# A graph attention layer on one core: identity transposes ahead of x, the first mask between the blocks of x, row factors later, and two more quarters of products on POOL

## The chip, the core and the metric

The kernel runs on one core of a Trainium2 chip. The metric is the device time of one execution in microseconds. Engines are named as the profile names them: PE (TensorE matmuls and transposes), PEld (its weight loads), DVE (VectorE), ACT (ScalarE), POOL (GpSimd), SP (SyncE, which only issues DMAs here).

## What is computed

One graph attention layer over N = 8192 nodes with 128 features, a residual and a layer norm. `adj` is an 8192 x 8192 matrix of int32, 268 MB, of which few entries are 1.

```python
Wh = x @ W                                       # 8192 x 128
e = (Wh @ a1)[:, None] + (Wh @ a2)[None, :]
e = where(e > 0, e, 0.2 * e)
e = where(adj > 0, e, -9e15)
h = elu(softmax(e, axis=1) @ Wh)
out = layernorm(x + h)
```

Because `e` is a sum of a row term s and a column term t, its exponential is a product: exp(s)·exp(t) where s + t > 0, and exp(0.2 s)·exp(0.2 t) elsewhere. So the kernel never forms an 8192 x 8192 matrix of floats. It forms two 0/1 masks, "edge and positive side" and "edge and negative side", and multiplies them on PE with two sets of column values: Wh (and a column of ones) scaled by exp(t), and by exp(0.2 t).

## The kernel before, in words

**Tiling.** The rows are split into 16 groups of 512 (`NG`), each of 4 blocks of 128 rows. A group runs over 16 *slabs* (`SLABS`); a slab is 512 columns of adj for the group's 512 rows, 1 MB, loaded by two DMAs of 512 KB. Slabs are numbered n = 0 to 255 through all groups. Four slabs fit in the ring `slab` (`RING`).

**What happens to a slab n**, in steps that the change and the prediction name:
1. ACT turns int32 into bytes 0 or 1: `normalize(n)`, line 494, tile `mask`.
2. DVE packs two slabs into one word tile: `pack(n)`, lines 755 (even n) and 759, 762 (odd n).
3. PE transposes the packed pair (line 1109, tile `psT`), for pairs 0 to 15; later pairs go by a transposing DMA.
4. DVE and ACT each compare half of the slab's columns, s against −t: `compare`, DVE line 768, ACT line 538, tile `x_sign`.
5. DVE joins mask and sign: `split(n)`, line 781, gives the positive side, and `rest(n)`, line 789, the negative side. Line 789 is what PE waits for.
6. PE multiplies: `products`, lines 1118, 1121 and 1124, into `acc` (and from group 2 on `psT`).

**The column values** `V` (tile `values`) are made once, in group 0, quarter by quarter (16 quarters, m = 0 to 15, one ahead of each slab's products). A value is kept as a high and a low fp16 part. For quarters 1 to 13 (`WIDE_Q`) POOL multiplies Wh with q1 and q2 (line 386, one instruction each), ACT casts the product to the high part (line 523, two instructions) and DVE subtracts for the low part (line 719, two instructions). For quarters 0, 14 and 15 ACT makes the high part straight from Wh by 8 small instructions (line 527) and DVE the low part by 8 small ones (line 722). The product of quarter m lies in the room of V's quarter m + 2, so 14 and 15 have no such room.

**The prologue.** SP loads x in 16 blocks of 256 KB, with slab 0 behind block 9, then slabs 1 to 3. ACT loads W and a. PE waits for both of these (`pe.wait_ge(w_in_landed, 32)`), transposes W, and then for each block g: `turn_x(g)` (4 fp32 transposes, line 1049), ACT copies the result out (line 468), `project_x(g-1)` (line 1059), and DVE and ACT each copy half of the result to `wh` (lines 674 and 474); DVE reduces it for a largest value (line 680). Behind the 16 blocks stand the column maxima (lines 686 to 705), the exponentials q1 and q2 (ACT, lines 504 and 505), their scaling (line 710), and the row factors: z08, zmin, zmax (DVE, lines 732, 737, 738), alpha and beta (ACT, lines 511, 512), which are only used when group 0 is evacuated. The flag `narrow` (line 742) picks the fast path; SP reads it before it issues slabs 4 and later.

**SP's queue in the prologue**, in order: the x blocks with slab 0, slabs 1 to 3, the store of s as lines (line 337), the broadcast load of `s_row` for groups 1 to 15 (line 340, 3840 KB), the read of `narrow`, and slab 4 (line 322), slab 5 and so on, slab n + 4 after `mask_ready` n + 1.

**Order in group 0 on DVE**, for slab m: compare for slab m + 1, pack of slab m + 2, low values of quarter m, split, rest. On ACT: high values of quarter m, compare for slab m, normalize of slab m + 2. Behind group 0 ACT copies the sums out (`evacuate`, lines 557, 558) and DVE combines them (line 798) before PE may start them again.

## Time and profile before

| | us |
|---|---|
| median of 3 runs | 1005.62 |
| the three runs | 1000.68, 1005.62, 1005.74 |
| the profiled execution, its own time | 1001.91 |
| its span in the trace | 1000.1 |
| PE busy | 965.9 (97%) |
| DVE busy | 924.6 (92%) |
| ACT busy | 887.9 (89%) |
| POOL busy | 202.4 (20%) |

All times in the rows below are from the start of the span. The launch lies around the span (1001.91 against 1000.1). The two halves of the story are the shares of each engine by stretch, and the waits where one engine has nothing to do; a busy share near 100% on an engine means little until one knows which stretch it is from.

### The profile page before, as it was taken

The numbers are of one execution on the slowest core, as the hardware profiler recorded it, in microseconds if no ns is written. First come the engines' busy times: TensorE is split into PE (matmuls) and PEld (weight loads), VectorE is DVE, ScalarE is ACT, GpSimd is POOL, SyncE is SP. The second block draws the span as 40 slices with busy tenths as digits, with TensorE's granted clock in tenths as the row PEclk, the third lists the DMA queues.
The fourth block names the chain that finished last, engine by engine and source line by source line (L and its number), as shares of the span: only waits on it lengthen the run. The fifth ranks groups of instructions, "written<-read, shape, count | busy, mean of one in ns | idle before, by whom it ended". The sixth has DMA issues, their size and how long they took to land.

```text
span 1000.1 us, 24012 instructions
## 1 busy us (share of the span) xinstructions
PE 965.9 (97%) x9098; PEld 850.9 (85%) x9098; DVE 924.6 (92%) x2379; ACT 887.9 (89%) x1038; POOL 202.4 (20%) x210
## 2 busy tenths in 40 slices
PE   7899779999999999999999999999999999999996
PEld 7798779988888888888888888888888888888885
DVE  5999888799999999999999999999998989999996
ACT  5899999799998999989998998999998988999861
POOL 0244021021311212021221302131131203112131
PEclk9999989999999999999999999999999999999998
DMA  9787799999999999999999999999999999999910
GB/s 293 274 318 245 260 330 342 281 340 323 297 304 301 345 328 326 318 290 351 333 320 317 328 309 327 348 310 321 334 307 319 322 302 311 331 346 321 320 31 27
DMA packets 226341, 301.34 MB, mean 301 GB/s; under 512 B 70256, under 2 KB 95024, under 8 KB 226096
## 3 DMA queue, kind: packets, MB, share of 16 engines
q10 hardware_dynamic: 142992, 251.49, 80.5%
q1 hardware_dynamic: 83232, 48.29, 18.2%
q8 instruction: 73, 1.20, 0.5%
q14 instruction: 44, 0.36, 0.1%
HBM read 280.82 MB, written 4.23 MB: 285 GB/s over the span
## 4 chain that ended last, share of the span: by engine, by line
PE 64%; DMA 12%; DVE 11%; ACT 7%; issue 3%; ACTq 2%; POOL 0%; DVEq 0%; SPq 0%; POOLq 0%
PE acc L1118 30%; PE psT L1121 28%; DMA slabs<-in_adj_dram 11%; ACT mask L494 3%; PE acc L1124 3%; DVE x_sign L768 3%; ACT x_sign L538 3%; ACTq L322 2%; PE acc L1059 1%; DVE shared L781 1%; DVE shared L789 1%; DVE values L719 1%; PE psT L1049 1%; DVE scratch L781 1%; DVE shared L759 0%
## 5 line engine op out<-in xcount | busy, mean ns | idle before, releaser
L1118 PE MATMUL acc<-values,shared 128*128 128x258 f16 x3840 | 858.7, 272 | 4.7 <-DVE scratch L803 2.7
L1121 PE MATMUL psT<-values,shared 128*128 128x258 f16 x3584 | 797.7, 273 | 0.0
L494 ACT ACTIVATE mask<-slabs 128x2048 uint8<-128x2048 int32 x256 | 487.3, 1905 | 53.0 <-DMA slabs<-in_adj_dram 29.4
L1118 PEld LDWEIGHTS acc<-values,shared 128*128 128x128 fp8e4 x3840 | 376.7, 98 | 56.9 <-issue 4.3
L1121 PEld LDWEIGHTS psT<-values,shared 128*128 128x128 fp8e4 x3584 | 343.3, 96 | 52.7
L538 ACT ACTIVATE x_sign<-s_row,steep_t 128x512 uint8<-128x512 f32 x512 | 338.8, 711 | 6.6 <-DVE shared L781 5.3
L768 DVE TENSOR_SCALAR x_sign<-s_row,neg_t 128x512 uint8<-128x512 f32 x512 | 248.9, 527 | 0.0
L789 DVE SCALAR_TENSOR_TENSOR shared<-shared 128x256 int32<-128x256 int32 x448 | 205.8, 500 | 0.0
L781 DVE SCALAR_TENSOR_TENSOR shared<-shared,x_sign 128x256 int32<-128x256 int32 x448 | 186.2, 456 | 4.8 <-issue 2.1
L421 POOL TENSOR_TENSOR scratch<-mean_wh,empty 128x512 f32<-128x512 f32 x15 | 18.4, 1229 | 391.7 <-DVE rden L819 391.7
L762 DVE SCALAR_TENSOR_TENSOR shared<-mask,shared 128x256 int32<-128x256 int32 x118 | 66.8, 566 | 4.1
L1118 PE MATMUL acc<-values,scratch 128*128 128x258 f16 x256 | 60.8, 277 | 8.3 <-DVE scratch L789 8.2
L1124 PE MATMUL acc<-values,shared 128*128 128x129 f16 x512 | 61.0, 225 | 0.0
L1124 PE MATMUL acc<-values,scratch 128*128 128x129 f16 x512 | 61.0, 224 | 0.0
L759 DVE SCALAR_TENSOR_TENSOR shared<-mask,shared 128x256 int32<-128x256 int32 x118 | 60.6, 514 | 0.0
L1124 PEld LDWEIGHTS acc<-values,shared 128*128 128x128 fp8e4 x512 | 51.1, 100 | 3.9
L1124 PEld LDWEIGHTS acc<-values,scratch 128*128 128x128 fp8e4 x512 | 50.7, 99 | 3.8
L427 POOL TENSOR_TENSOR scratch<-scratch,numbers 128x512 f32<-128x512 f32 x15 | 19.3, 1288 | 164.5 <-ACT scratch L566 164.5
L755 DVE SCALAR_TENSOR_TENSOR shared<-mask 128x256 int32<-128x256 int32 x118 | 49.9, 423 | 0.0
L798 DVE SCALAR_TENSOR_TENSOR scratch<-acc,alpha,scratch 128x129 f32<-128x129 f32 x60 | 20.7, 347 | 28.6 <-ACT rest_part L558 28.3
L386 POOL TENSOR_TENSOR values<-shared,q 128x516 f32<-128x516 f32 x26 | 27.6, 1081 | 66.7 <-DVE q L710 32.9
L1118 PEld LDWEIGHTS acc<-values,scratch 128*128 128x128 fp8e4 x256 | 25.6, 100 | 9.3 <-issue 9.3
(121 smaller groups left out, 536.4 us busy)
## 6 DMA issues: line engine op xcount, KB each, us to landing
slabs<-in_adj_dram ACTq DMA_DIRECT2D x464, 512.0 KB, 8.8
slabs<-in_adj_dram SPq DMA_DIRECT2D x48, 512.0 KB, 5.6
values<-in_x_dram SPq DMA_DIRECT2D x16, 256.0 KB, 5.6
scratch<-in_x_dram ACTq DMA_DIRECT2D x16, 256.0 KB, 8.2
s_row<-s_line SPq DMA_DIRECT2D x1, 3840.0 KB, 11.9
out_dram<-scratch ACTq DMA_DIRECT2D x15, 256.0 KB, 11.3
shared<-shared SPq DMA_TRANSPOSE x112, 8.5
out_dram<-scratch SPq DMA_DIRECT2D x4, 64.0 KB, 1.5
```

The source lines that it names most:

```text
L386: nc.gpsimd.tensor_tensor(prod, wh[:, cs, 0:C1], q[:, cs].unsqueeze(2).broadcast_to([P, SC, C1]), ALU.mult).then_inc(prod_ready, 1)
L494: nc.scalar.activation(mask[n % MB], slab[n % RING], ACT.Sign).then_inc(mask_ready, 1)
L538: ins = nc.scalar.activation(above[m % IB][:, c * GROUP:(c + 1) * GROUP], s_row[:, g * GROUP:(g + 1) * GROUP], ACT.Relu, bias=steep_t[:, m ...
L755: nc.vector.scalar_tensor_tensor(pair, high, 1, low, ALU.logical_shift_left, ALU.bitwise_or).then_inc(pack_ready, 1)
L759: nc.vector.scalar_tensor_tensor(pair, low, 2, pair, ALU.logical_shift_left, ALU.bitwise_or).then_inc(join_step, 1)
L762: nc.vector.scalar_tensor_tensor(pair, high, 3, pair, ALU.logical_shift_left, ALU.bitwise_or).then_inc(pack_ready, 1)
L768: ins = nc.vector.tensor_scalar(above[m % IB][:, c * GROUP:(c + 1) * GROUP], s_row[:, g * GROUP:(g + 1) * GROUP], neg_t[:, c0 + c:c0 + c + ...
L781: nc.vector.scalar_tensor_tensor(sides(pos_words(g, n % PB))[:, q], turned_mask(n), SIDE_BITS[n % 2][q], sides(above_words[n % IB])[:, q], ...
L789: ins = nc.vector.scalar_tensor_tensor(sides(neg_words(g, n % PB))[:, q], turned_mask(n), SIDE_BITS[n % 2][q], sides(pos_words(g, n % PB)) ...
L1118: ins = mm(acc[r][:, 0:2 * C1], pos[:, at:at + P], values_of[:, 0:2, :], start=start, stop=stop and apart, skip_group_check=True)
L1121: return mm(neg_acc[r][:, 0:2 * C1], neg[:, at:at + P], values_of[:, 2:4, :], start=start, stop=stop, skip_group_check=True)
L1124: ins = mm(acc[r][:, 2 * C1:3 * C1], neg[:, at:at + P], values_of[:, k, :], start=False, stop=stop and k == 3, skip_group_check=True)
```

## The change

It has five parts. (1) PE runs 10 transposes of the identity as soon as POOL has made it, and takes `turn_x(0)` ahead of the transpose of W; W and a have a semaphore each. (2) The mask of slab 0 is made by ACT in two halves, behind blocks 8 and 11 of x; DVE compares for slab 0 behind block 11 and packs slab 0 behind block 13, so normalize(0), compare(0) and pack(0) are gone from behind the blocks, and `normalize(1)` and ACT's own compare for slab 0 move up. (3) The row factors move: DVE makes z08, zmin and zmax behind rest(0), ACT makes alpha and beta in slab 3. (4) In group 0 DVE's split(0) and rest(0) stand ahead of its compare for slab 1. (5) `WIDE_Q` is extended to quarters 14 and 15; the products of 14 lie in the tile of the turned x blocks (now one tile `x_turned`), and that of 15's first half in `rest_part`; the second half of 15 stays as it was.

```diff
+    WARM = 10
+    EARLY = 1
...
+        x_turned = sb("x_turned", [P, 2 * SC * C1], F32)
+        rest_words = sb("rest_part", [P, RB * C1], F32)
...
         def prods(m):
-            return [v_words[:, (m + 2) * QW + k * SC * C1:(m + 2) * QW + (k + 1) * SC * C1]
-                    .rearrange("p (c w) -> p c w", w=C1) for k in range(2)]
+            room = (v_words[:, (m + 2) * QW:(m + 3) * QW] if m + 2 < VQ else
+                    x_turned[:, :] if m + 2 == VQ else rest_words[:, :]
+                    ).rearrange("p (k c w) -> p k c w", c=SC, w=C1)
+            return [room[:, k] for k in range(room.shape[1])]
...
-        WIDE_Q = range(1, VQ - 2)
+        WIDE_Q = range(1, VQ)
...
         @block.scalar
...
+            def half_sign(n, q):
+
+                if q == 0:
+                    act.wait_ge(slab_landed[n], 32)
+                ins = nc.scalar.activation(mask[n][:, q], slab[n][:, q], ACT.Sign)
+                if q == 1:
+                    ins.then_inc(mask_ready, 1)
...
                 keep_wh(g - 1)
+                if g == 9:
+                    half_sign(0, 0)
+                if g == 12:
+                    half_sign(0, 1)
...
-            normalize(0)
+            normalize(1)
             act.wait_ge(bias_ready, 2)
             nc.scalar.activation(q1[:, :], neg_t[:, :], ACT.Exp, bias=stat[:, T_NEG], scale=-1.0).then_inc(q_ready, 1)
             nc.scalar.activation(q2[:, :], neg_t[:, :], ACT.Exp, bias=stat[:, T_NEG_LEAK], scale=-LEAK).then_inc(q_ready, 1)
-            normalize(1)
...
+            compare(0, 0, 0)
...
             high_values(0)
...
                     if first and m:
                         high_values(m)
-                    elif first:
+                    if first and m == 3:
                         factors()
...
-                    compare(g, m, g * SLABS + m)
+                    if not first or m:
+                        compare(g, m, g * SLABS + m)
...
         @block.vector
...
             for g in range(NG):
                 keep_wh(g)
                 largest_wh(g)
+                if g == 3:
+                    dve.wait_ge(wh_dve, 1)
+                    dve.wait_ge(wh_act, 1)
+                    link(nc.vector.tensor_scalar(neg_t[:, 0:EARLY * SC], wh[:, 0:EARLY * SC, D], -1.0, None, ALU.mult))
+                if g == 11:
+                    dve.wait_ge(srow_copied, 1)
+                    compare(0, 0, 0)
+                if g == 13:
+                    pack(0)
...
-                    if not first:
+                    if not first or m == 0:
                         split(g, n)
+                    if first and m == 0:
+                        rest(g, n)
+                        row_factors()
                     if m + 1 < SLABS:
                         compare(g, (m + 1) * SC, m + 1)
...
-            for m in range(AHEAD):
-                pack(m)
-            compare(0, 0, 0)
+            pack(1)
             low_values(0)
...
         @block.tensor
         def _(pe):
             mm = nc.tensor.matmul
-            pe.wait_ge(w_in_landed, 32)
+            pe.wait_ge(consts_ready, 1)
+            for _ in range(WARM):
+                nc.tensor.transpose(psT[3][:, 0:P], ident[:, :], ident[:, :])
             pe.wait_ge(consts_ready, 3)
...
+            turn_x(0)
+            pe.wait_ge(w_in_landed, 16)
             nc.tensor.transpose(p_wh[0][0][:, 0:D], w_in[:, 0:D], ident[:, :]).then_inc(wt_ready, 1)
-            turn_x(0)
+            pe.wait_ge(a_in_landed, 16)
             pe.wait_ge(wt_copied, 1)
```

**The order on DVE, from the write of `narrow` to the first compare of group 0.** In these rows a line number is that of the program the row is from, then stand the operation, the tile written and the tiles read. Before, the packs of slabs 0 and 1 and the compare for slab 0 stand behind `narrow`, and the compare for slab 1 ahead of split(0):

```order
L742 CAST narrow<-stat 128x1
L755 SCALAR_TENSOR_TENSOR packed<-mask 128x256
L759 SCALAR_TENSOR_TENSOR packed<-mask,packed 128x256
L762 SCALAR_TENSOR_TENSOR packed<-mask,packed 128x256
L768 TENSOR_SCALAR x_sign<-s_row,neg_t 128x512 x2
L722 SCALAR_TENSOR_TENSOR values<-shared,q,values 128x129 x8
L317 TENSOR_LOAD narrow
L317 ISA x2
L1015 COMPARE_AND_BRANCH
L768 TENSOR_SCALAR x_sign<-s_row,neg_t 128x512 x2
L755 SCALAR_TENSOR_TENSOR packed<-mask 128x256
L781 SCALAR_TENSOR_TENSOR scratch<-psT,x_sign 128x4x64 x2
```

The same place of the changed program (its lines 814 and 822 are split and rest, 792 to 796 the row factors):

```order
L802 CAST narrow<-stat 128x1
L706 SCALAR_TENSOR_TENSOR packed<-mask,packed 128x256
L709 SCALAR_TENSOR_TENSOR packed<-mask,packed 128x256
L781 SCALAR_TENSOR_TENSOR values<-shared,q,values 128x129 x8
L327 TENSOR_LOAD narrow
L327 ISA x2
L1049 COMPARE_AND_BRANCH
L814 SCALAR_TENSOR_TENSOR scratch<-psT,x_sign 128x4x64 x2
L822 SCALAR_TENSOR_TENSOR scratch<-psT,scratch 128x4x64 x2
L792 TENSOR_SCALAR z<-shared,stat 128x64
L795 TENSOR_SCALAR zmin<-z 128x64
L796 TENSOR_SCALAR zmax<-z 128x64
```

One pack and one compare are gone from behind `narrow`, split and rest of slab 0 have moved ahead of the compare for slab 1, and the row factors stand behind them.

**The order on ACT, from the copy of the lines of s to the first compares.** Before:

```order
L487 COPY s_lines<-acc 64x128
L494 ACTIVATE mask<-slabs 128x2x2x512
L504 ACTIVATE q<-neg_t,stat 128x64
L505 ACTIVATE q<-neg_t,stat 128x64
L494 ACTIVATE mask<-slabs 128x2x2x512
L527 ACTIVATE values<-shared,q 128x129 x8
L317 TENSOR_LOAD narrow
L317 ISA x2
L633 COMPARE_AND_BRANCH
L511 ACTIVATE alpha<-zmin 128x64
L512 ACTIVATE beta<-zmax 128x64
L538 ACTIVATE x_sign<-s_row,steep_t 128x512 x2
```

The changed program at that place (its line 516 is the mask, 534 the compare, 561 the small high values, 558 a cast):

```order
L509 COPY s_lines<-acc 64x128
L516 ACTIVATE mask<-slabs 128x2x2x512
L526 ACTIVATE q<-neg_t,stat 128x64
L527 ACTIVATE q<-neg_t,stat 128x64
L534 ACTIVATE x_sign<-s_row,steep_t 128x512 x2
L561 ACTIVATE values<-shared,q 128x129 x8
L327 TENSOR_LOAD narrow
L327 ISA x2
L656 COMPARE_AND_BRANCH
L516 ACTIVATE mask<-slabs 128x2x2x512
L558 CAST values<-values 128x4x129 x2
```

One whole mask is gone (it stands in two halves among the x blocks), the compare for slab 0 has moved ahead of the high values of quarter 0, and alpha and beta are gone from here.

**The order on ACT in slabs 13 to 15 of group 0.** Before, quarters 14 and 15 are 8 small instructions each:

```order
L523 CAST values<-values 128x4x129 x2
L538 ACTIVATE x_sign<-s_row,steep_t 128x512 x2
L494 ACTIVATE mask<-slabs 128x2x2x512
L527 ACTIVATE values<-shared,q 128x129 x8
L538 ACTIVATE x_sign<-s_row,steep_t 128x512 x2
L494 ACTIVATE mask<-slabs 128x2x2x512
L527 ACTIVATE values<-shared,q 128x129 x8
```

and in the changed program:

```order
L558 CAST values<-values 128x4x129 x2
L534 ACTIVATE x_sign<-s_row,steep_t 128x512 x2
L516 ACTIVATE mask<-slabs 128x2x2x512
L558 CAST values<-x_turned 128x4x129 x2
L534 ACTIVATE x_sign<-s_row,steep_t 128x512 x2
L516 ACTIVATE mask<-slabs 128x2x2x512
L558 CAST values<-rest_part 128x4x129
L561 ACTIVATE values<-shared,q 128x129 x4
```

Eight small instructions have become two casts in quarter 14, and one cast with four small ones in quarter 15; DVE's low values change in the same way. POOL has three more products in group 0, and nothing moves on SP.

## Rows read from the trace of the kernel before

**Rows 1.** Busy time by stretch: us, engines with counts, PEclk, DMA share, GB/s.

```profile
60.00:70.00 10.00, 10.00 (x127) 9.53 (x125) 9.96 (x22) 9.30 (x12) 4.10 (x4) 1.00 0.83 295
110.00:120.00 10.00, 7.36 (x96) 6.63 (x93) 9.21 (x29) 10.00 (x11) 0.00 (x0) 1.00 0.78 259
200.00:600.00 400.00, 399.21 (x3587) 346.87 (x3586) 382.67 (x981) 370.64 (x414) 79.48 (x78) 1.00 1.08 321
```

**Rows 2.** PE in group 1: start, us, instructions, [idle before <-releaser].

```profile
121.17 0.27 PE L1118 MATMUL acc<-values,shared 128*128 128x258 f16 x1 [2.04 <-DVE scratch L798]
...
139.19 0.40 PE L1109 MATMUL psT<-ident_h,shared 128*128 128x128 f16 x4 [2.74 <-DVE shared L762]
```

**Rows 3.** SP's issue of s_row, its landing time, slab 4 in the chain.

```profile
34.33 0.35 SPq L340 DMA_DIRECT2D s_row<-s_line  x1
...
s_row<-s_line SPq DMA_DIRECT2D x1, 3840.0 KB, 11.9
...
39.02 10.11 DMA slabs<-in_adj_dram
```

**Rows 4.** ACT in order of time: a block of x, the mask of slab 4.

```profile
14.65 0.38 ACT L474 COPY shared<-acc 128x260 f32<-128x260 f32 x1 [0.31 <-PE acc L1059]
15.08 0.59 ACT L468 COPY x_t<-psT 128x512 f32<-128x512 f32 x1
...
49.16 1.91 ACT L494 ACTIVATE mask<-slabs 128x2048 uint8<-128x2048 int32 x1 [0.95 <-DMA slabs<-in_adj_dram]
```

**Rows 5.** DVE in order of time: a block of x, behind the blocks, pack(4).

```profile
15.98 0.43 DVE L674 COPY shared<-acc 128x260 f32<-128x260 f32 x1 [0.17 <-PE acc L1059]
...
35.03 1.10 DVE L732 TENSOR_SCALAR z<-shared,stat 128x64 f32<-128x64 f32 x1
...
37.31 0.15 DVE L742 CAST narrow<-stat 128x1 int32<-128x1 f32 x1
...
38.75 0.88 DVE L768 TENSOR_SCALAR x_sign<-s_row,neg_t 128x512 uint8<-128x512 f32 x2
...
51.10 0.42 DVE L755 SCALAR_TENSOR_TENSOR packed<-mask 128x256 int32<-128x256 int32 x1 [0.23 <-ACT mask L494]
```

**Rows 6.** PE in order of time: its start, and up to the first product.

```profile
5.08 0.47 PE L1072 MATMUL acc<-ident,w_in 128*128 128x128 f32 x1 [5.08 <-DMA a_in<-in_L_gnn_a_dram]
...
6.48 1.09 PE L1049 MATMUL psT<-ident,values 128*128 128x128 f32 x4
7.37 1.94 PE L1059 MATMUL acc<-w_in,x_t 128*128 128x130 f32 x8
...
11.35 0.60 PE L1068 MATMUL psT<-ident,shared 128*128 128x128 f32 x4
...
39.22 0.39 PE L1109 MATMUL psT<-ident_h,packed 128*128 128x128 f16 x4
...
44.33 0.27 PE L1118 MATMUL acc<-values,scratch 128*128 128x258 f16 x1 [3.28 <-DVE scratch L789]
```

**Rows 7.** The identity on POOL; issue to landing of x block 0.

```profile
1.34 0.29 POOL L375 TENSOR_SCALAR_AFFINE_SELECT ident<-ident 128x128 f32<-128x128 f32 x1 [0.25 <-POOL ident L373]
...
values<-in_x_dram SPq DMA_DIRECT2D x1, 256.0 KB, 3.4
```

**Rows 8.** The end of group 0 in order of time: ACT, then DVE.

```profile
95.44 0.63 ACT L523 CAST values<-values 128x516 f16<-128x516 f32 x1 [0.20 <-POOL values L386]
...
99.95 2.44 ACT L527 ACTIVATE values<-shared,q 128x129 f16<-128x129 f32 x8
...
95.47 1.56 DVE L768 TENSOR_SCALAR x_sign<-s_row,neg_t 128x512 uint8<-128x512 f32 x2
...
97.29 1.29 DVE L719 TENSOR_TENSOR values<-values 128x516 f16<-128x516 f32 x2
...
105.46 0.42 DVE L755 SCALAR_TENSOR_TENSOR packed<-mask 128x256 int32<-128x256 int32 x1 [0.64 <-ACT mask L494]
105.80 2.19 DVE L722 SCALAR_TENSOR_TENSOR values<-shared,q,values 128x129 f16<-128x129 f32 x8
```

More of the change, by code:

```diff
@@ L126, in gat_kernel @@
         above_words = [x_sign[:, :].bitcast(I32)[:, k * W4:(k + 1) * W4] for k in range(IB)]
-        x_t = [sb(f"x_t{k}", [P, GROUP], F32) for k in range(2)]
+        x_t = [x_turned[:, k * GROUP:(k + 1) * GROUP] for k in range(2)]
         q1 = sb("q1", [P, NC], F32)
@@ L264, in gat_kernel @@
         z_ready = sem("z_ready")
+        z_step = sem("z_step")
         q_ready = sem("q_ready")
@@ L544, in _, with factors, high_values @@
             act.wait_ge(steep_ready, 1)
+            compare(0, 0, 0)
+            def factors():
+                act.wait_ge(z_ready, 2)
+                nc.scalar.activation(alpha[:, :], zmin[:, :], ACT.Exp).then_inc(q_ready, 1)
+                nc.scalar.activation(beta[:, :], zmax[:, :], ACT.Exp, scale=-1.0).then_inc(q_ready, 1)
+            def high_values(m):
+                if m == 0:
+                    act.wait_ge(qs_ready, 4)
+                if m - 2 in WIDE_Q:
+                    act.wait_ge(low_parts, m - 1)
+                for k, q in enumerate((q1, q2)):
+                    if m in WIDE_Q and k < len(prods(m)):
+                        act.wait_ge(prod_ready, 2 * (m - WIDE_Q[0]) + k + 1)
+                        ins = nc.scalar.copy(V[:, m * SC:(m + 1) * SC, 2 * k, :], prods(m)[k])
+                    else:
+                        for c in range(m * SC, (m + 1) * SC):
+                            ins = nc.scalar.activation(V[:, c, 2 * k, :], wh[:, c, 0:C1], ACT.Copy, scale=q[:, c:c + 1])
+                    ins.then_inc(high_act, 1)
+            act.wait_ge(xt_ready, NG)
+            high_values(0)
             def evacuate(g):
@@ L735, in _ @@
-            dve.wait_ge(dve_step, chained[0])
-            nc.vector.tensor_scalar(stat[:, NARROW_F], stat[:, RANGE], NARROW, None, ALU.is_le).then_inc(dve_step, 1)
-            nc.vector.tensor_scalar(zmin[:, :], z08[:, :], 0.0, None, ALU.min).then_inc(z_ready, 1)
-            nc.vector.tensor_scalar(zmax[:, :], z08[:, :], 0.0, None, ALU.max).then_inc(z_ready, 1)
-            nc.vector.tensor_scalar(stat[:, TO_MEAN], stat[:, WH_INV], 1.0 / N, None, ALU.mult).then_inc(dve_step, 1)
-            chained[0] += 2
@@ new lines, in _ @@
+            for g in range(NG):
+                keep_wh(g)
+                largest_wh(g)
+                if g == 3:
[7 more added lines that the diff above has]
+                    pack(0)
@@ new lines, in _, with low_values @@
+            dve.wait_ge(qs_ready, 4)
+            def low_values(m):
+                cs = slice(m * SC, (m + 1) * SC)
+                for k, q in enumerate((q1, q2)):
+                    dve.wait_ge(high_act, 2 * m + k + 1)
+                    if m in WIDE_Q and k < len(prods(m)):
+                        ins = nc.vector.tensor_tensor(V[:, cs, 2 * k + 1, :], prods(m)[k], V[:, cs, 2 * k, :], ALU.subtract)
+                    else:
+                        for c in range(m * SC, (m + 1) * SC):
+                            ins = nc.vector.scalar_tensor_tensor(V[:, c, 2 * k + 1, :], wh[:, c, 0:C1], q[:, c:c + 1],
+                                                                 V[:, c, 2 * k, :], ALU.mult, ALU.subtract)
+                ins.then_inc(low_parts, 1)
@@ new lines, in take_mean, with row_factors @@
+            def take_mean():
+                dve.wait_ge(wt_ready, 3)
+                nc.vector.tensor_scalar(mean_wh[:, :], p_mean, stat[:, TO_MEAN], None, ALU.mult).then_inc(mean_taken, 1)
+            def row_factors():
+                nc.vector.tensor_scalar(z08[:, :], wh[:, :, D + 1], stat[:, T_MAX], 1.0 - LEAK, ALU.add,
+                                        ALU.mult).then_inc(z_step, 1)
+                dve.wait_ge(z_step, 1)
+                nc.vector.tensor_scalar(zmin[:, :], z08[:, :], 0.0, None, ALU.min).then_inc(z_ready, 1)
+                nc.vector.tensor_scalar(zmax[:, :], z08[:, :], 0.0, None, ALU.max).then_inc(z_ready, 1)
@@ L847, in group @@
                         pack(i)
-                    if first:
-                        if m:
-                            low_values(m)
+                    if first and m:
+                        low_values(m)
                         split(g, n)
-                    rest(g, n)
+                    if not first or m:
+                        rest(g, n)
                     if first and m == SLABS - 1:
```

121 lines of the change are left out of this document (42 added, 79 removed).

## The prediction

> **What bounds the kernel now.** I read the stretches first. From 200 to 600 us PE is busy 399.21 of 400 us [rows 1]: there the time is PE's work, and the change touches none of it. So it can only pay by letting PE reach that state earlier, and I look for the chain that decides when. In group 0, at 60 to 70 us, PE reads 10.00 of 10 us but DVE 9.96 too; at 110 to 120 us PE has only 7.36, and ACT 10.00 [rows 1]. PE's own waits in group 1 are for DVE: 2.04 us ahead of 121.17 for the combine of group 0's sums, 2.74 us ahead of 139.19 for a pack [rows 2]. After that PE is full. So the chain from the x blocks through DVE and ACT to about 140 us sets the end, and a microsecond saved on PE alone in group 0 is worth nothing.
>
> Where does that chain hang? In its early part on slab 4. SP issues the broadcast of s_row at 34.33, which lands after 11.9 us, at 46.2; the second half of slab 4 is issued at 39.02 and takes 10.11 us, to 49.13 [rows 3]. ACT waits 0.95 us for it and masks it from 49.16 [rows 4]; DVE waits 0.23 us for that mask at 51.10 [rows 5]. From there to its next wait for ACT at 105.46 DVE is full, 9.96 of 10 us [rows 1].
>
> **The change part by part.**
>
> *PE's start.* PE begins at 5.08, released by a, the last of two small loads [rows 6]. x block 0 was issued at 0.75 as SP's first DMA and lands after 3.4 us, at about 4.15 [rows 7]. Now turn_x(0) begins there. The chain W transposed, copied by DVE, multiplied with a, then turn_x(1) and project_x(0), was filled by turn_x(0) before (0.85 us); now it has a hole there. W's transpose comes at 5.05, the small product at about 5.9 for 6.40 before. So this order alone gives 0.5 us.
>
> The 10 transposes of the identity can begin when POOL's select has ended, at 1.63 [rows 7]. Four transposes took 1.09 us at 6.48 and 0.60 at 11.35 [rows 6], some 0.21 us each (start to start) early on; ten fill 1.7 to 3.9, before x is there, so they displace nothing. What they may buy is the clock: the granted clock reads 1.00 in every stretch here, but these rows show PE at the lower of its levels (1.2 GHz) until about 11 us and at 2.4 GHz behind, having worked since 5.08. project_x(0), turn_x(2) and project_x(1) stand between 7.37 and the turn of s at 11.35 [rows 6], and all but the last bit of them ran at the lower level. If the rise comes 3.4 us earlier because work began 3.4 us earlier (1.7 for 5.08), it falls into project_x(0), about 3.1 us of that stretch halve, and I get 0.5 + 1.5 = **2.0 us** at the turn of s. Bounds: 0.5 if the identity does nothing for the clock, 3.0 if the rise comes before turn_x(1).
>
> A rule of the Trainium skill speaks against this (TensorE: Matmul & The Clock Gate, Part 4: PE-mode transpose): a transpose does not count as PE being busy in the way a matmul does, so it would not bring the full clock. By the rule the term is 0.5, by the row-based reading 2.0. The trace does not separate them: its first long run of real matmuls starts at 7.37, before the rise as well.
>
> *Work put between the x blocks.* A block takes PE 1.33 us. ACT is idle 0.31 us in a block, and its copy of a turned block (0.59 us at 15.08) ends at 15.67, and the projection that needs it starts 0.54 us behind that, once PE is through with the next turn. Half a mask is half of 1.91 [rows 4], 0.95 us as an estimate. It stands ahead of such a copy, so PE is late by 0.95 − 0.54 = 0.4 us, twice: **−0.8 us**. From below, 0 if PE's queue rides over it; from above, 1.9 if nothing does. On DVE the compare is 0.88 us for its two instructions and the pack 0.42 [rows 5], 1.2 us of engine time with overlaps; DVE is idle 0.17 us a block [rows 5] and gets 0.4 more when PE is late. About 0.2 of it is left at the last block: **−0.2 us** (bounds 0 and 1.1). Four values of −t at block 3 are one small instruction in that idle time: nothing, and 0.3 us if uncovered.
>
> So everything behind the blocks, s_row's load with it, comes earlier by 2.0 − 1.0 = **1.0 us** (−2.4 to 3.0 with the bounds of both).
>
> *Behind the blocks.* ACT saves one whole mask, 1.8 us. DVE saves z08 (1.10 us while POOL multiplies [rows 5]), zmin, zmax, one pack and one compare; `narrow` comes some 1.8 us earlier than 37.31 [rows 5] in addition. DVE's low values of quarter 0 then end at about 38.7, but the transposes of pair 0 stand on PE behind 28 matmuls of the mean and end at 39.6 [rows 6], so split(0) waits for PE. The first product moves from 44.33 [rows 6] to about 41.1, less the 1.0: a shift of over 4 us that is plain to see and mostly worthless, for slab 4 is next. SP issues it behind s_row. s_row's 3840 KB took 11.9 us, 3.1 us for 1000 KB; slab 4's 1024 KB were complete 2.9 us behind it, though its issue came 7 us before s_row had landed [rows 3]. That is the rate of a queue worked off in order, and s_row is not made earlier by `narrow`. It is a little faster than s_row alone, so some of slab 4 was under way beside it, and I allow **0.3 us**. Bounds: 0 if the queue is strictly in order, 1.8 if slab 4 lands as much earlier as it is issued. ACT will stand at slab 4's mask some 3 us instead of 0.95, and DVE behind it.
>
> The row factors (0.2 to 1.1 us each on DVE, two exponentials on ACT of together 0.4) move into that same wait: nothing. Without it, about 0.6 us.
>
> *Quarters 14 and 15.* ACT: 8 instructions of together 2.44 us become two casts of 0.63 [rows 8], of which they hold the engine 1.1 us: −1.3, and half of that for quarter 15. DVE: 2.19 us become 1.29 [rows 8], −0.9 and −0.45, and its waits for ACT's masks (0.64 at 105.46 [rows 8] and as much in the next slab, 1.3 in all) go, for ACT is early. Against it, a compare beside POOL's products costs 1.56 us [rows 8] where it costs 0.88 alone [rows 5]: one of the two compares is hit. DVE: 0.9 + 0.45 + 1.3 − 0.7 = 1.95. ACT: 1.3 + 0.65, less 0.3 for a product that POOL has not ready, 1.65. PE's wait at 121.17 ends with DVE's combine of block 0, which stands behind DVE's own work, and block 3's copy on ACT is not needed until 2.7 us later: **1.9 us** (bounds 0.6, if both compares are hit and half of the waits stay, and 2.6, if none is hit).
>
> From 121 us on all engines hang on each other, and the gain passes on until PE is full.
>
> **The sum.** 1.0 + 0.3 + 1.9 = 3.2 us. On the profiled execution, 1001.91 (span 1000.1 and 1.8 around it), that is 998.7. This execution is 3.7 below the median of 1005.62; the four known are 1000.68, 1001.91, 1005.62 and 1005.74, mean 1003.5. I forecast **1000.3**, which is that mean less 3.2; its own range is 996.5 to 1003.5, because the runs of this one kernel already lie 5 us apart. A measurement of this kernel tells about 0.5% (5 us) from no change.
>
> **The rivals.**
> - *Slab 4 follows `narrow`.* The DMA halves overlap with s_row instead of queueing. For it: slab 4's last bytes came a little faster than s_row's. Against: they came behind all of s_row. 1.0 + 1.8 + 1.9 = 4.7 us, 1003.5 − 4.7 = 998.8. Chance 0.15. The Trainium skill (DMA: Bandwidth & Descriptors, Queues, rings and completion order) says that each DMA engine consumes descriptors in ring order, which is the 0.3 case; the landings agree.
> - *The identity buys no clock.* 0.5 instead of 2.0: 3.2 − 1.5 = 1.7 us, 1001.8. For it: before, the rise came behind the first projections; against: PE was at work from 5.08, mostly with transposes, and the projections had run 3.5 us when it came. Chance 0.22. (The Trainium skill's page TensorE: Matmul & The Clock Gate, in its Part 4, would have it so.)
> - *Quarters 14 and 15 give nothing* since DVE and POOL hold each other up: at 0.6 for 1.9 it is 1.0 + 0.3 + 0.6 = 1.9 us in sum, 1001.6. Chance 0.10.
> - *The x blocks pay for it all: slower.* ACT's half masks are not ridden over (1.9) and DVE's compare and pack stay at the end (1.1), with a start gain of 0.5: 0.5 − 3.0 + 0.3 + 1.9 = −0.3, 1003.8; it decides once the blocks lose over 2.7 us with that start. A half mask that also makes the later blocks late by ACT's missing 0.3 us each would cost up to 6 × 0.3 more, 1005.6. For it: ACT has only 0.31 us a block to catch up. Against: 0.54 us of slack in front of each projection. Chance 0.10.
>
> My forecast has 0.43. The line of 0.5% below the median of before is 1000.6. The forecast lies on it, slab 4's rival below it, the other three above, and the runs scatter by more than these differences: half of 0.43, most of 0.15 and some 0.08 of the rest make 0.40 for faster by over 0.5%; 0.07 for slower by as much, all from the last rival and the scatter; 0.53 within. The range that holds 8 in 10 reaches down to the slab 4 rival and the clock's upper bound on the lower runs (1001.9 − 4.7 − 1.0 = 996) and up to little gain on the median (1005.6 − 0.5): 996 to 1005.
>
> **What would show it.** PE's first real block at about 4.2 and four transposes at 0.60 us by about 8; project_x 0.4 us late at blocks 10 and 13; SP's issue of s_row at about 33.3; the first product near 40; ACT waiting some 3 us for slab 4, landed about 1.3 us earlier; the combine's release of PE at about 118 for 121.17, and the wait for a pack at about 136 for 139.19. I am wrong if slab 4 comes much earlier than s_row does, if PE is still slow at 10 us, or if the half masks push whole blocks.

## The result: a little slower, where a little faster was forecast

| | before | changed |
|---|---|---|
| median, us (20 executions each) | 1002.55 (1000.18 to 1010.2) | 1007.97 (1003.45 to 1013.55) |
| ratio of the means, 95% interval | 1 | 1.0049 [1.0031, 1.0067] |
| profiled execution, us (its span) | 1001.91 (1000.1) | 1013.55 (1011.7) |

The time lies above the range of the forecast. The profiled execution of the changed kernel is its slowest, 5.6 us over its median, so its trace shows the loss larger than it usually is. A trace is one execution. Two programs that are the same up to slab 32 (before and e5 of the experiments, the changed kernel and e6) begin slab 24 at 149.00 and 148.14, and at 149.34 and 148.05, so times of the front are good to about 1 us.

PE of the changed kernel at its start, in order of time (start, us, instruction, [idle before <-releaser]); [rows 6] answer to it:

```profile
1.69 2.40 PE L1077 MATMUL psT<-ident 128*128 128x128 f32 x10 [1.69 <-POOL ident L385]
4.22 1.08 PE L1085 MATMUL psT<-ident,values 128*128 128x128 f32 x4
5.10 0.42 PE L1110 MATMUL acc<-ident,w_in 128*128 128x128 f32 x1
6.00 0.56 PE L1113 MATMUL psT<-a_in,w_t 128*128 128x2 f32 x2 [0.47 <-DVE w_t L688]
...
7.30 1.94 PE L1095 MATMUL acc<-w_in,x_turned 128*128 128x130 f32 x8
...
9.89 1.86 PE L1095 MATMUL acc<-w_in,x_turned 128*128 128x130 f32 x8
11.58 0.60 PE L1104 MATMUL psT<-ident,shared 128*128 128x128 f32 x4
...
42.39 0.27 PE L1156 MATMUL acc<-values,scratch 128*128 128x258 f16 x1 [0.75 <-DVE scratch L822]
```

The ten transposes of the identity stand where they were expected and displace nothing. But the projection at 9.89 still takes 1.86 us for eight products, which is the lower level, and the turn of s comes at 11.58, for 11.35 before. The first product is 1.94 us earlier, where over 4 were forecast.

ACT at the first half mask and at slab 4, then SP and DVE, in order of time ([rows 3, 4, 5] answer):

```profile
21.54 0.38 ACT L492 COPY shared<-acc 128x260 f32<-128x260 f32 x1 [0.31 <-PE acc L1095]
21.81 1.06 ACT L484 ACTIVATE mask<-slabs 128x1024 uint8<-128x1024 int32 x1
22.77 0.58 ACT L478 COPY x_turned<-psT 128x512 f32<-128x512 f32 x1
...
50.91 1.91 ACT L516 ACTIVATE mask<-slabs 128x2048 uint8<-128x2048 int32 x1 [4.11 <-DMA slabs<-in_adj_dram]
...
34.79 0.35 SPq L350 DMA_DIRECT2D s_row<-s_line  x1
37.59 2.59 SPq L332 DMA_DIRECT2D slabs<-in_adj_dram  x4
...
52.86 0.42 DVE L702 SCALAR_TENSOR_TENSOR packed<-mask 128x256 int32<-128x256 int32 x1 [2.87 <-ACT mask L516]
```

The slabs' loads are issued from 37.59, and ACT stands 4.11 us for slab 4, which it masks at 50.91 for 49.16. DVE's pack follows at 52.86 for 51.10: 1.76 us late. The quarters 14 and 15 give that back. DVE's first step of slab 16, changed and before:

```profile
115.27 0.74 DVE L814 SCALAR_TENSOR_TENSOR shared<-psT,x_sign 128x256 int32<-128x256 int32 x2
```

```profile
115.32 0.74 DVE L781 SCALAR_TENSOR_TENSOR shared<-psT,x_sign 128x256 int32<-128x256 int32 x2
```

PE of the changed kernel in group 1, and DVE's first step of slab 24, changed and before:

```profile
121.31 0.27 PE L1156 MATMUL acc<-values,shared 128*128 128x258 f16 x1 [2.22 <-DVE scratch L831]
...
139.32 0.40 PE L1147 MATMUL psT<-ident_h,shared 128*128 128x128 f16 x4 [2.73 <-DVE shared L709]
```

```profile
149.34 0.42 DVE L814 SCALAR_TENSOR_TENSOR shared<-psT,x_sign 128x256 int32<-128x256 int32 x1 [2.58 <-PE acc L1162]
```

```profile
149.00 0.42 DVE L781 SCALAR_TENSOR_TENSOR shared<-psT,x_sign 128x256 int32<-128x256 int32 x1 [2.37 <-PE acc L1124]
```

At 150 us, where PE becomes full, the changed kernel is 0.34 us late. At the end it is 11.6 us late. So the loss lies in the part of which the forecast said that the change touches none of it. Stretches of the changed kernel, and below them one of before, columns as in [rows 1]:

```profile
200.00:600.00 400.00, 397.45 (x3570) 345.20 (x3569) 381.30 (x978) 368.71 (x412) 78.27 (x76) 1.00 1.07 319
```

```profile
150.00:980.00 830.00, 819.89 (x7502) 713.55 (x7500) 777.36 (x1986) 751.55 (x839) 161.67 (x156) 1.00 1.05 310
```

```profile
150.00:980.00 830.00, 827.31 (x7598) 721.75 (x7596) 786.74 (x2013) 752.05 (x840) 164.99 (x160) 1.00 1.04 311
```

PE stands idle for 10.1 us of these 830, for 2.7 before; 9.0 of the 10.1 lie between 550 and 950 us. How it comes to stand shows at a change of groups. The rows are in order of time, at the largest of its waits:

```profile
763.15 1.91 ACT L516 ACTIVATE mask<-slabs 128x2048 uint8<-128x2048 int32 x1 [1.96 <-DMA slabs<-in_adj_dram]
...
766.92 1.91 ACT L516 ACTIVATE mask<-slabs 128x2048 uint8<-128x2048 int32 x1 [0.64 <-DMA slabs<-in_adj_dram]
...
768.74 0.35 ACT L579 ACTIVATE scratch<-psT,beta 128x129 f32<-128x129 f32 x1
768.99 0.36 ACT L580 ACTIVATE rest_part<-acc,alpha 128x129 f32<-128x129 f32 x1
...
769.38 0.35 DVE L831 SCALAR_TENSOR_TENSOR scratch<-acc,alpha,scratch 128x129 f32<-128x129 f32 x1 [3.89 <-ACT rest_part L580]
...
770.27 0.37 PE L1156 MATMUL acc<-values,shared 128*128 128x258 f16 x1 [3.56 <-DVE scratch L836]
```

ACT works its queue in order. It waits 1.96 and 0.64 us for two slabs that will be used 25 to 30 us later. Behind these masks stand the copies that drain the finished group's sums; DVE's combine waits 3.89 us for them, and PE, which needs the same banks for the next group, 3.56. While PE waits the clock falls: the granted clock read 1.00 at 765 to 769 us and 0.52 at 769 to 776. In these 7 us PE is busy for 5.7 and gets through 27 instructions, where before it gets through 65 in 7.0, so by an estimate from these rows the lower level costs 2.8 us. With the 7.4 us of idle time that came in addition that is 10.2 of the 11.3 us that the trace loses behind slab 24. The waits between 150 and 980 us, in total, times, longest, first before and then changed:

```profile
ACT mask L494 <- DMA slabs<-in_adj_dram: 28.5, 44, 2.8
...
PE acc L1118 <- DVE scratch L803: 2.7, 5, 0.8
```

```profile
ACT mask L516 <- DMA slabs<-in_adj_dram: 36.5, 46, 2.3
...
PE acc L1156 <- DVE scratch L836: 9.7, 7, 3.6
```

### The profile page after: what moved, and what is told of

It reads as the page before. It is cut to its first block, busy times and chain, and to the rows that moved or that the text cites. A ratio compares the mean times of both kernels' runs of the same rounds, so it can differ in the third digit from the quotient of the medians.

```text
span 1011.7 us, 24024 instructions
## 1 busy us (share of the span) xinstructions
PE 973.0 (96%) x9108; PEld 854.2 (84%) x9108; DVE 924.4 (91%) x2371; ACT 885.4 (88%) x1030; POOL 204.7 (20%) x213
## 4 chain that ended last, share of the span: by engine, by line
PE 51%; DMA 17%; DVE 16%; ACT 8%; issue 5%; ACTq 2%; DVEq 0%; POOL 0%; SPq 0%; POOLq 0%
PE acc L1156 24%; PE psT L1159 22%; DMA slabs<-in_adj_dram 15%; DVE x_sign L715 4%; ACT mask L516 3%; ACT x_sign L534 3%; PE acc L1162 3%; DVE shared L814 3%; DVE shared L822 2%; ACTq L332 2%; DMA shared<-shared 2%; DVE values L778 1%; PE acc L1095 1%; DVE shared L706 1%; DVE scratch L814 1%
## 5 line engine op out<-in xcount | busy, mean ns | idle before, releaser
L715 DVE TENSOR_SCALAR x_sign<-s_row,neg_t 128x512 uint8<-128x512 f32 x512 | 255.1, 539 | 0.0
L822 DVE SCALAR_TENSOR_TENSOR shared<-shared 128x256 int32<-128x256 int32 x448 | 199.1, 485 | 0.0
L814 DVE SCALAR_TENSOR_TENSOR shared<-shared,x_sign 128x256 int32<-128x256 int32 x448 | 183.4, 450 | 10.7 <-DMA shared<-shared 6.0
L709 DVE SCALAR_TENSOR_TENSOR shared<-mask,shared 128x256 int32<-128x256 int32 x118 | 66.5, 564 | 4.1
L706 DVE SCALAR_TENSOR_TENSOR shared<-mask,shared 128x256 int32<-128x256 int32 x118 | 64.5, 546 | 0.0
L1162 PEld LDWEIGHTS acc<-values,scratch 128*128 128x128 fp8e4 x512 | 50.7, 99 | 3.8
L443 POOL TENSOR_TENSOR veps<-mv,numbers 128x4 f32<-128x4 f32 x15 | 4.1, 273 | 146.0 <-DVE mv L861 146.0
## 6 DMA issues: line engine op xcount, KB each, us to landing
s_row<-s_line SPq DMA_DIRECT2D x1, 3840.0 KB, 11.5
out_dram<-scratch ACTq DMA_DIRECT2D x15, 256.0 KB, 11.6
```

What stands on the lines that cost most here:

```text
L706: nc.vector.scalar_tensor_tensor(pair, low, 2, pair, ALU.logical_shift_left, ALU.bitwise_or).then_inc(join_step, 1)
L709: nc.vector.scalar_tensor_tensor(pair, high, 3, pair, ALU.logical_shift_left, ALU.bitwise_or).then_inc(pack_ready, 1)
L715: ins = nc.vector.tensor_scalar(above[m % IB][:, c * GROUP:(c + 1) * GROUP], s_row[:, g * GROUP:(g + 1) * GROUP], neg_t[:, c0 + c:c0 + c + ...
L814: nc.vector.scalar_tensor_tensor(sides(pos_words(g, n % PB))[:, q], turned_mask(n), SIDE_BITS[n % 2][q], sides(above_words[n % IB])[:, q], ...
L822: ins = nc.vector.scalar_tensor_tensor(sides(neg_words(g, n % PB))[:, q], turned_mask(n), SIDE_BITS[n % 2][q], sides(pos_words(g, n % PB)) ...
L1162: ins = mm(acc[r][:, 2 * C1:3 * C1], neg[:, at:at + P], values_of[:, k, :], start=False, stop=stop and k == 3, skip_group_check=True)
```

## Experiments

Ratios are of the means, to the kernel before on the same chip, with their 95% intervals; its median there stood between 1001.72 and 1002.55. Twelve executions of a kernel unless noted. "At slab 24" is where DVE begins that slab (149.00 before), the entry of the part in which PE is full; it is read from one execution each, and differences of 1 us in it mean little.

**The parts that the diff separates.** `e1_layout`: before, with the tiles placed as in the changed kernel. `e3_wide`: that, and POOL's products for quarters 14 and half of 15. `e2_front`: the changed kernel without these products and with before's tiles.

The edit of e2 against the changed kernel, but for the tiles, which go back to their places of before; e1 and e3 are built on before and have the tiles `x_turned` and `rest_words` of the diff above, e3 with `range(1, VQ)` as well:

```diff
-        WIDE_Q = range(1, VQ)
+        WIDE_Q = range(1, VQ - 2)
```

> The kernel before, with the tiles of the changed kernel: the turned x blocks and rest_part lie behind the tile shared, so that x_sign and scratch lie 6208 and 2112 bytes further on. No instruction is added, removed or moved. Theory A (the loss comes from the new places of x_sign and scratch in the memory, which the engines and the transfers share from group 1 to the end): 0.4 to 0.6% slower, about 1007.5 for 1002.5, and ACT's waits for slabs from 150 to 980 us near 36 us as in the changed kernel, where they are 28.5 before. Theory B (the loss is brought by the front edits: another meeting of transfers and engines): no change, ratio 1.000, waits near 28. Theory C (quarters 14 and 15): no change.

> The kernel before with quarters 14 and half of 15 on POOL alone, which needs the new tiles. In the trace rest(15) should end some 1.7 us earlier than before and PE be full 1.4 to 1.7 us earlier. If that is all: ratio 0.9985 (theory B). Theory A (layout): 1.0040 less 0.0015, about 1.003. Theory C (the new products themselves disturb later groups, as their rooms x_turned and rest_part are in use late): 1.004 to 1.006, where e1 shows no change.

> The changed kernel without quarters 14 and 15 on POOL and with every tile where it lies before: identity transposes, turn_x(0) ahead, half masks, compare and pack between the x blocks, row factors later. The traces give its own price directly: slab 4 masked 1.75 us later than before (50.91 for 49.16), so 1.8 us slower, ratio 1.0018, if nothing else is behind the loss (theory A, where the layout brings the rest). Theory B (front edits bring all of the loss): ratio 1.005 to 1.007, since the 1.7 us that quarters 14 and 15 give back are missing too. Theory C: 1.0018.

Measured: e1 1004.73, ratio 1.0024 [1.0004, 1.0045]; e3 1004.07, 1.0009 [0.9985, 1.0033]; e2 1008.69, 1.0065 [1.0043, 1.0086] (6 executions). So the front edits carry the loss. For the new places alone e1 lies between the two forecasts; e11, below, has them too and stands at 1.001, so they are at most a small part of the loss. The products do what they should: from slab 8 to slab 16 DVE takes 33.4 us in e3 (79.58 to 112.95) and in the changed kernel (81.92 to 115.27), and 35.1 in e1 and before (80.17 to 115.32), which makes 1.8 us. e3 enters slab 24 at 147.12, 1.9 us early, but nothing of it is seen in its mean.

**Slab 4 ahead of the broadcast.** `e4_slab4_first`: the changed kernel, with SP issuing slab 4 as soon as slab 0 is masked, ahead of s_line and s_row.

```diff
+            sp.wait_ge(mask_ready, 1)
+            load_slab(sp, RING)
             sp.wait_ge(lines_ready, 1)
```

> The changed kernel with one more edit: SP issues slab 4 as soon as the second half mask of slab 0 is made (about 27 us), ahead of the store of s and of the broadcast of s_row, instead of behind them. If slab 4 stands in SP's queue behind s_row (my reading): ACT's wait of 4.11 us for it goes, DVE's 2.87 us too, DVE is ahead by up to 2.9 us at pack(4), and the time falls by 2 to 3 us against the changed kernel, 1005.5 for 1008. Rival: slab 5 and slab 6 behind s_row take the wait over one slab later, and under 1 us is gained. Rival: what the prologue gains is not carried through groups 1 to 15, and nothing is gained though PE is full 2.5 us earlier.

Measured: 1003.61, 1.0034 [1.0008, 1.006]. ACT no longer waits for slab 4 and masks it at 45.64 for 50.91; slab 24 comes at 147.03. So slab 4 is not late when it does not stand behind s_row in SP's queue. Of the 2.3 us at slab 24 the ratios have 1.5 (1.0034 for the changed kernel's 1.0049), and their intervals overlap.

**Fewer bytes of slabs.** `e5_light_before` and `e6_light_after` leave out 6% of them, a quarter of every fourth slab from slab 32 on, so that the masks of these slabs are partly those of an earlier slab:

```diff
+                h = 1 if n >= 32 and n % 4 == 3 and q == 1 else 2
-                eng.dma_start(slab[k][:, q, :, :], adj_pairs[:, 2 * g + q, :, m * SC * P:(m + 1) * SC * P]
+                eng.dma_start(slab[k][:, q, 0:h, :], adj_pairs[:, 2 * g + q, 0:h, m * SC * P:(m + 1) * SC * P]
```

> Kernel before, but from slab 32 on every fourth slab is loaded by three quarters (6 % of the slabs' bytes left out, so the masks of these slabs are partly those of an earlier slab). Its trace had ACT wait 28.5 us in all for slabs, the PE full, and the DMA engines busy throughout. Theory D (late slabs cost the steady part what it loses): ACT's waits for slabs fall under 12 us, the PE waits almost nothing for the sums to be drained, 998 to 1001 us, 1 to 4 us under before, with less scatter between executions. Theory E (the PE alone sets the pace, the transfers are covered): no change within 0.1 %, 1002.3.

> The changed kernel with the same loads left out. Theory D: what it lost between 150 and 980 us (some 11 us in its profiled execution, 5 us in the medians) is gone; it ends within 1 us of the light version of before, 998 to 1001, and its waits of the PE for drained sums fall from 9.7 us to under 3. Theory E (something else of the changed order, not the slabs, costs it): it stays 5 us above the light version of before, about 1007.

Measured: 998.33 (996.39 to 1001.57, 11 executions) and 998.33 (995.89 to 999.68), ratios 0.9962 [0.9946, 0.9978] and 0.9964 [0.9949, 0.9979]. The whole difference of 5.4 us is gone, and most of the scatter. The waits of the light version of the changed kernel, 150 to 980 us:

```profile
ACT mask L517 <- DMA slabs<-in_adj_dram: 6.7, 11, 1.1
...
PE acc L1157 <- DVE scratch L837: 0.8, 2, 0.5
```

36.5 and 9.7 us have become 6.7 and 0.8 (in e5 28.5 and 2.7 have become 13.6 and 2.6). That the steady part's loss goes through late slabs is shown for these two kernels. It holds for the identity too: e6 has it and e5 has not, and they are level. The total of ACT's waits does not rank kernels, though: e12, below, is the fastest with all its bytes and has 33.0 us of them. What counts is where they fall, ahead of the copies at a change of groups or elsewhere. For before, PE's time alone is not the bound that [rows 1] suggest: it has 4 us to give as well.

**Which front edit.** `e7_plain_blocks` puts slab 0's mask, compares and pack back behind the blocks of x. `e8_old_start` leaves out the identity and has W ahead of block 0. `e11_no_identity` leaves out the identity alone (`WARM = 0`). The edit of e7 on ACT; on DVE the work at blocks 3, 11 and 13 goes in the same way:

```diff
-                if g == 9:
-                    half_sign(0, 0)
-                if g == 12:
-                    half_sign(0, 1)
```

> The changed kernel with slab 0's mask, its compares and its pack back where before has them, behind the last block of x; all else as changed (start order, the identity, row factors later, products by POOL for quarters 14 and 15). Theory F (the mask between the blocks is what costs: slab 4's load then goes into the broadcast of the row and lands 1.7 us late, and the entry into the steady part is worse): 1001 to 1004, some 5 us under the changed kernel, and ACT's wait for slab 4 under 1.5 us. Theory G (the start order or the row factors cost, or any change of the entry does): 1007 to 1009.

> The changed kernel without the ten transposes of the identity and with W turned before block 0 of x, as before; all else as changed. If the start costs nothing and gives nothing, as its trace reads (the full clock came at 11 us either way, 0.07 us gained at the first projection): 1007.5 to 1009, within 0.1 % of the changed kernel. If the work ahead of the first block is what disturbs it: 1002 to 1005.

> The changed kernel without the identity, block 0 of x still turned ahead of W. Theory H: as the kernel with the old start, 1002.5 to 1004.5. Theory J (the order costs it): 1007 to 1009, as the changed kernel.

Measured: e7 1007.72, 1.0043 [1.0022, 1.0064] (10 executions); e8 1003.37, 1.0012 [0.9994, 1.0029]; e11 1003.09, 1.001 [0.9986, 1.0033]. e7 enters 1.1 us ahead of before (slab 24 at 147.88), with a wait of 0.81 us for slab 4, and still loses: theory F falls. What e7 has and e8 and e11 lack is the identity, though the intervals of e7 and e11 overlap; the order of W and block 0 makes no difference (e8 and e11). The next runs take the identity by itself.

**The identity alone.** `e9_before_identity` is before with the ten transposes at the head; `e17_identity_again` is the same kernel once more; `e10_before_identity_late` has them at 33 us.

```diff
+            pe.wait_ge(consts_ready, 1)
+            for _ in range(10):
+                nc.tensor.transpose(psT[3][:, 0:P], ident[:, :], ident[:, :])
             pe.wait_ge(w_in_landed, 32)
```

> Kernel before with nothing added but the ten transposes of the identity ahead of W. Theory H (the identity is what the steady part pays for: kernels with it have stood 0.34 to 0.65 % over before, kernels without it 0.09 to 0.24 %): 1005 to 1008, 0.3 to 0.5 % over before, though the trace shows no stage before 150 us any later. Theory J (the order of W and block 0 costs it, or chance between builds): 1002 to 1004.

> Kernel before with the ten transposes at the head, run again (1006.3, ratio 1.0052, the first time). If the cost belongs to the kernel: ratio 1.0026 to 1.0078 again. If it was chance between sets of executions, as the twenty waits at no cost suggest: 0.999 to 1.002.

> Kernel before with the same ten transposes put at about 32.6 us, ahead of the first sums of values, where the PE waits anyway. Theory H1 (it is twenty more instructions ahead in the PE's code, which move its fetches of code against the groups of slabs): the same as the kernel with them at the start, 1005 to 1008 where that one is. Theory H2 (it is the work at the very start): 1002 to 1004. Both allow 0.5 us for what the path past 33 us may lose.

Measured: 1006.28, 1.0052 [1.0026, 1.0078]; again 1005.26, 1.0033 [1.0005, 1.006]; late 1007.3, 1.006 [1.0035, 1.0086]. The cost repeats, in before as in the changed kernel, and not because the work comes early. The front doesn't show it: e9's trace is 1.1 us ahead of before at slab 24, and its median is 4.6 us behind. The trace of e9 is of its fastest execution (1002.54), so it doesn't show the loss either. Of the two theories ahead of e10, H2 (it is the work at the very start) falls here.

**Place in PE's code.** Ten transposes are twenty instructions more ahead of all that follows. `e13_before_waits20`, `e14_before_waits64` and `e15_before_waits128` put 20, 64 and 128 instructions there that only wait for a semaphore long set (two waits make one instruction, so the loop runs to 40, 128 and 256). `e18_light_waits64` is e14 with the light loads.

```diff
+            for _ in range(40):
+                pe.wait_ge(consts_ready, 1)
             pe.wait_ge(w_in_landed, 32)
```

> Kernel before with twenty instructions more at the head of the PE's code that only wait for a semaphore that is set by then (no transposes). If the place in the code is what costs (theory H1): 1005 to 1008, 0.3 to 0.6 % over before, as with the ten transposes, which are twenty instructions too. If the work of the transposes costs: within 0.1 % of before, 1001.5 to 1003.

> The same with 64 such instructions: fetches of a block every 14.3 us over 256 instructions or so would come 3.6 us earlier in each group. By the place in the code the time may go anywhere between 1000 and 1008, but not be tied to the twenty's; if only a fetch just ahead of the end of a group costs, it is now 3.6 us ahead and the time is back near before, 1001 to 1003. If place doesn't matter: 1001.5 to 1003 and the twenty too. At about 20 to 50 ns each they end before the data of W, so the start is unchanged.

> The same with 128 (half the distance between two fetches): as for 64, the fetches 7.1 us earlier in each group. If place matters only at one distance: 1001 to 1003, plus up to 2 us if the waits themselves run past 5 us and delay W.

> Kernel before with 64 waiting instructions at the head of the PE's code and with a quarter of every fourth slab left unloaded from slab 32 on (part of those masks is stale). Theory D (late slabs carry the loss): the light version's 998.3 plus the front's 2.0 to 4, 1000 to 1003. If the instructions cost in another way: 1008 to 1012.

Measured: e13 1002.86, 0.9996 [0.997, 1.0022]; e14 1016.93, 1.0137 [1.0103, 1.0171] (6 executions); e15 1014.82, 1.0102 [1.0069, 1.0135] (6); e18 1007.46, 1.005 [1.003, 1.0071]. Twenty waits cost nothing, so the number of instructions ahead is not what the identity costs: theory H1 falls, as it was put. The estimate of their length was wrong too. PE of e14 at its start, then DVE at its slab 24:

```profile
8.70 0.45 PE L1074 MATMUL acc<-ident,w_in 128*128 128x128 f32 x1 [8.70 <-issue]
8.94 1.06 PE L1051 MATMUL psT<-ident,values 128*128 128x128 f32 x4
```

```profile
152.94 0.42 DVE L781 SCALAR_TENSOR_TENSOR shared<-psT,x_sign 128x256 int32<-128x256 int32 x1 [2.74 <-PE acc L1126]
```

PE starts 3.6 us late, slab 24 comes 3.9 us late, and the median is 14.4 us late: over 10 us are lost in the steady part with no work added. e15 is 10.5 us late at slab 24 and 12.3 in the median, but its trace, the slowest of its six executions (1008.61 to 1021.63), takes 9.1 us more than before from slab 24 to the end. In e18 the loss against e5 is 9.1 us, of which 5.1 stand at slab 24 of the two traces. Of the steady part's 10.5 us in e14, 4.0 are left, where fewer bytes left nothing of the changed kernel's 5; so e14 loses in another way besides, and this forecast of theory D failed.

**Both findings together.** `e12_slab4_no_identity` is e4 without the identity; `e16_slab4_old_start` has W ahead of block 0 in addition.

```diff
-    WARM = 10
+    WARM = 0
```

> The changed kernel with slab 4 issued ahead of the row's broadcast (as in the run above) and without the identity. Its front was 2.0 us ahead of before at slab 24. If slabs bound the steady part (theory D, which the light versions bear out), only what the slab stream gained counts, and without the identity's cost: 1000 to 1003, at best level with before. If the front's 2 us pass on: 999 to 1001.

> The changed kernel with slab 4 ahead of the row's broadcast, without the identity, and with W turned ahead of block 0 of x as before. If slab 4 early is worth what it was with block 0 first (0.26 % under before): 999 to 1001.5, ratio 0.996 to 0.9995. If that was chance: 1002 to 1004.

Measured: e12 1000.13, 0.9974 [0.9951, 0.9996]; e16 1001.11, 0.9981 [0.9961, 1.0001]. e12 beats both kernels: 0.26% under before, 0.75% under the changed one. Its ACT masks slab 4 without a wait, and its slab 24:

```profile
46.62 1.90 ACT L518 ACTIVATE mask<-slabs 128x2048 uint8<-128x2048 int32 x1
```

```profile
146.06 0.42 DVE L816 SCALAR_TENSOR_TENSOR shared<-psT,x_sign 128x256 int32<-128x256 int32 x1 [2.34 <-ACT x_sign L536]
```

Of 2.94 us at slab 24, 1.6 are there in the medians.

## Why the forecast was wrong, step by step

*"From 121 us on all engines hang on each other, and the gain passes on until PE is full"*, with the change touching nothing behind it: this is the step that failed, and with it the sign. The changed kernel enters 0.34 us late and loses 5.4 in the median. [rows 1] show PE at 399.21 of 400 us, and I took that for a bound that holds whatever comes in. The waits between 150 and 980 us say otherwise: ACT stood 28.5 us for slabs, and its queue has the copies that PE needs at each change of groups behind such waits. In the changed kernel PE stood 9.7 us there for 2.7. With 6% fewer bytes the loss was gone, and before itself became 4 us faster.

*The identity* was given 1.5 us of gain, or nothing in the rival. It costs: against the same kernel without it (by the ratios, some of them from different chips) 0.33 to 0.60% in before (e9, e17, e10), 0.4% in the changed kernel (e11, e8), 0.5 to 0.6% with slab 4 first (e4 against e12 and e16). It bought no clock: the turn of s comes at 11.58, and over all traces whose PE starts by 5.5 us the rise lies between 8.7 and 11.5 us with it ahead of x and between 8.3 and 11.5 without it. The rival was right in that, and with it the Trainium skill (TensorE: Matmul & The Clock Gate, Part 4: PE-mode transpose), by which transposes don't count for the clock; the trace agrees, as far as the identity's ten go. No case of mine had it cost anything. How it does stays open: it is neither the time at which the work is done (e10) nor the twenty instructions (e13), and with 6% fewer bytes it costs nothing (e6 against e5).

*The order at the start*: 0.5 us forecast, 0.07 measured (project_x(0) at 7.30 for 7.37). W's transpose came at 5.10 and the small product at 6.00, close to the 5.05 and 5.9 of the forecast. The mistake is in the value of before: the forecast has the small product at 6.40, and the trace has PE begin it at 6.20. turn_x(1) then begins at 6.41 for 6.48.

*The half masks*: 0.8 us forecast. Each takes 1.06 us where I estimated 0.95, and makes PE 0.4 us late; DVE's reductions behind the blocks begin at 32.52 for 31.43. This step held. With no gain in front of it, s_row is issued 0.46 us later instead of 1.0 earlier. On DVE the two packs beside POOL's products then take 0.76 and 1.15 us for 0.42, and the first product gains 1.9 us instead of over 4.

*Slab 4*: 0.3 us of gain forecast, 1.76 of loss measured. The reading that it hangs on s_row's place in the queue and not on `narrow` was right, and e4 shows it by going around it. In the changed kernel the second half of slab 4, issued at about 38.2, is there at 50.9, some 12.7 us later, for 10.11 before. Counted from the issue of s_row it lands after 16.1 us for 14.8, and that is the failed term. Four loads issued close together are not the reason: e7 has them too, and its second half landed 11.2 us behind its issue. What e7 lacks is the half masks, and e2, e6, e8 and e11 have them and land 15.8 to 16.2 us behind s_row's issue. How the half masks do it is open. The Trainium skill (DMA: Bandwidth & Descriptors, Queues, rings and completion order) has each DMA engine consume its descriptors in ring order; the landings behind s_row agree with that, and the later half coming later for an earlier issue is not explained by it.

*Quarters 14 and 15*: 1.9 us forecast. From DVE's pack of slab 4 (1.76 late) to slab 16 (0.05 early) the changed kernel gains 1.8, and e3 has the same 1.8 against e1. The mechanism and the size were right, though one wait for ACT's mask did not vanish (0.30 us of it is left at 111 us). What is lost again from slab 16 to slab 24 (0.4) is within the scatter of single traces.

*The sum*: the change was forecast at 3.2 us of gain and measured at 5.4 of loss. Of these 8.6 us, 3.5 are the front (3.2 early forecast, 0.34 late found) and 5.1 the steady part, with the identity's cost in it; the split is good to about 1 us, since e6, the same program up to slab 32, was 1 us early there.

## What to carry to other kernels

An engine that is busy all the time is a bound only while nothing it depends on is late: read the waits of the engines that feed it too, and take out a few per cent of a transfer to see who sets the pace. Where an in-order engine has a wait for a transfer ahead of a copy that frees another engine's buffers, a late transfer stops both. Work that "displaces nothing" is not free until it has been measured by itself, and half a per cent needs many executions: those of before lay up to 14.7 us apart on one chip (998.4 to 1013.07).

## What the runs showed of the hardware

- An instruction on PE that only waits for a semaphore long set is not 20 to 50 ns long: with 64 of them PE's first transpose came at 8.70 us, with 128 at 15.59, which is 0.108 us each. How either number makes the steady part some 9 us longer in its trace is not explained here.
- The rise of PE's clock to 2.4 GHz came at about 11.5 us in the changed kernel, which had worked since 1.69, between 9.1 and 9.7 us in e11, without the identity and at work since 4.31, at about the same time in e9, with it, and some 3 us behind the first instruction in e14 (12.31: four transposes in 0.60 us). It also moves by itself: at about 11 us in before, and at 8.6 in e1, which has the same instructions (its four transposes at 9.00 take 0.60 us). The identity did not move it beyond that.
- Behind group 0 the clock falls again while PE waits for other engines. The granted clock read 0.72 at 138 to 150 us in before and in the changed kernel. In e1, e2 and e4 it also read 0.83 at 118 to 128, where before, e3 and the changed kernel read 1.00; these three take 35.4 to 35.8 us from slab 16 to slab 24, the others 33.7 to 34.2. So two executions with the same work ahead can enter the steady part 2 us apart.
- Each of DVE's packs at 36.66 and 37.46 in the changed kernel, beside POOL's products, took 0.76 and 1.15 us for 0.42.
- With 6% fewer bytes the DMA share of the steady part still read 1.03 to 1.08, for 1.06 to 1.08 with all of them, and the executions scattered over 4 to 5 us instead of 10: the share did not tell how much slack the transfers had.
